# Attention and feed-forward layer on 8 cores: projection weights in one space, a smaller first phase, and another order of rotation, transfers and scores

## What was changed

The query, key and value weights share one space, so that each weight tile is split by one instruction of ScalarE and one of VectorE. The x tiles have eight buffers in place of four. The first phase projects one key and one query tile (k0, q0); k1 is projected after it. VectorE rotates k0 and q0 after one tile of `w_second` in place of five. The first two tiles go out and come in ahead of the loads of `w_late`; the edge tables are loaded ahead of the later tiles' transfers. The projections of v1, q2 and v2 stand between the first score units, v3 between the first scores by key. Counts of spare matmuls and the order of `wo` and scale loads change too.

```diff
--- before.py
+++ after.py
@@ -61,12 +61,13 @@
 GU_ROWS = COPIES[2] + GROUPS
 SZ, DOWN_Z = GROUPS * 2 * INNER // P, IT * HID // P
 
-X_RING = 4
+X_RING = 8
 W_RING = 3
 WO_RING = 4
 W_PARTS = 2 * W_RING
 Q_FROM = (0, 1, 3, KV_HEADS)
 W_GROUPS = (("w_first", KV + P), ("w_second", KV + 2 * P), ("w_late", HID - Q_FROM[2] * P))
+W_AT = (0, KV + P, 2 * KV + 3 * P)
 W_LOADS = len(W_GROUPS) * KT
 W_SLOT = max(width for _, width in W_GROUPS)
 FIRST_PAIRS = 3
@@ -125,18 +126,19 @@
 
 
 
-ROPES = (("k", 0), ("q", 0), ("k", 1)) + tuple(("q", n) for n in range(1, KV_HEADS))
+ROPES = (("k", 0), ("q", 0), ("q", 1), ("k", 1)) + tuple(("q", n) for n in range(2, KV_HEADS))
 FIRST_ROPES = 5
 ROPE_AT = {tile: r for r, tile in enumerate(ROPES)}
 FIRST_BANK = {("k", 0): 6, ("k", 1): 7, ("v", 0): 3, ("v", 1): 4, ("v", 2): 7, ("v", 3): 6, ("q", 0): 5, ("q", 1): 2, ("q", 4): 6}
-FIRST_ORDER = (("k", 0), ("q", 0), ("k", 1))
-THEN_ORDER = (("q", 1), ("v", 0), ("v", 1), ("q", 2))
+FIRST_ORDER = (("k", 0), ("q", 0))
+THEN_ORDER = (("k", 1), ("q", 1), ("v", 0))
+BESIDE_SCORES, FILLS_BEHIND = (("v", 1), ("q", 2), ("v", 2)), (4, 10, 14, 16, 16, 12)
 Q_BANK = 5
 AHEAD = 4
 
 
 
-IDLE_FIRST, IDLE_ROWS, IDLE_BIAS, IDLE_TURN, IDLE_GROUP = 10, {5: 5, 6: 11}, 12, (11, 4), 4
+IDLE_FIRST, IDLE_ROWS, IDLE_BIAS, IDLE_TURN, IDLE_GROUP = 10, {2: 4, 5: 4}, 6, (11, 4), 4
 WO_FROM = 4
 OUT_FROM = 5
 OUT_TILES = {5: (0, 1), 6: (2, 3, 4), 7: (5,)}
@@ -297,8 +299,7 @@
         sem = lambda name: ctx.enter_context(nc.semaphore(name))
 
 
-        wq_space = sb("wq_space", [P, 2 * KT * HID], F16)
-        kv_space = sb("kv_space", [P, 2 * KT * 2 * KV], F16)
+        w_space = sb("w_space", [P, 2 * KT * QKV], F16)
         x_space = sb("x_space", [P, 2 * 2 * PER_KV * PROBS + 2 * KT * SEQ], F16)
         w_in = sb("w_in", [P, max(W_PARTS * W_SLOT, WO_RING * HID)], F32)
         q_stack = sb("q_stack", [P, HEADS * T], F16)
@@ -311,9 +312,8 @@
             piece = piece if dt is F16 else piece.bitcast(dt)
             return piece.rearrange(pattern, **sizes) if pattern else piece
 
-        wq = [view(wq_space, a * KT * HID, KT * HID, F16, "p (k n) -> p k n", k=KT) for a in range(2)]
-        wo = wq
-        wkv = [view(kv_space, a * KT * 2 * KV, KT * 2 * KV, F16, "p (k n) -> p k n", k=KT) for a in range(2)]
+        w16 = [view(w_space, a * KT * QKV, KT * QKV, F16, "p (k n) -> p k n", k=KT) for a in range(2)]
+        wo = [view(w_space, a * KT * HID, KT * HID, F16, "p (k n) -> p k n", k=KT) for a in range(2)]
         sz = sb("sz", [P, 2 * INNER], F16)
         x_in = [view(x_space, s * 2 * SEQ, SEQ, F32) for s in range(X_RING)]
         x_at = 2 * 2 * PER_KV * PROBS
...
@@ -489,13 +489,17 @@
         def flat(table):
             return table.rearrange("g n -> (g n)").rearrange("(p n) -> p n", p=P)
 
-        def w_pieces(n):
-
-            group = n // KT
-            queries = slice(Q_FROM[group] * P, Q_FROM[group + 1] * P)
-            if group == len(W_GROUPS) - 1:
-                return ((wq, queries, 0),)
-            return (wkv, slice(group * KV, (group + 1) * KV), 0), (wq, queries, KV)
+        def w_columns(n):
+
+            at = W_AT[n // KT]
+            return slice(at, at + W_GROUPS[n // KT][1])
+
+        def columns(kind, n):
+
+            if kind == "v":
+                return slice(W_AT[1], W_AT[1] + KV)
+            at = W_AT[0] + P + n * P if kind == "k" else W_AT[1] + KV + (n - 1) * P if n else W_AT[0]
+            return slice(at, at + P)
 
         block = ctx.enter_context(nc.Block())
 
@@ -568,41 +572,46 @@
             for kt in range(KT):
                 load_x(kt)
                 load_w(kt)
-                if kt == KT - 2:
-                    sp.dma_start(rot[:, :], d["rot"]).then_inc(rot_in, 16)
+            sp.dma_start(rot[:, :], d["rot"]).then_inc(rot_in, 16)
             for n in range(KT, 2 * KT):
                 load_w(n)
             sp.dma_start(ks[96:128, :, :], d["indicator"]).then_inc(const_in, 16)
             sp.dma_start(c16[:, :], d["c16"]).then_inc(const_in, 16)
             sp.dma_start(c32[:, :], d["c32"]).then_inc(const_in, 16)
             sp.dma_start(ident32[:, :], d["ident32"]).then_inc(const_in, 16)
-            for n in range(2 * KT, W_LOADS - 2):
-                load_w(n)
             for r in range(2):
                 send_out(r)
             for r in range(2):
                 send_in(r)
+            for n in range(2 * KT, 2 * KT + 3):
+                load_w(n)
+            send_out(2)
+            send_out(3)
+            send_in(2)
+            for s in range(2):
+                sp.dma_start(edge_diag[s][:, :, :, :].rearrange("p j n w -> p (j n w)"), d["edge0"]).then_inc(edge_in, 16)
+            for n in range(2 * KT + 3, W_LOADS - 2):
+                load_w(n)
+            send_in(3)
             for n in range(W_LOADS - 2, W_LOADS):
                 load_w(n)
-            for r in range(2, FIRST_ROPES):
-                send_out(r)
-                send_in(r)
-            for s in range(2):
-                sp.dma_start(edge_diag[s][:, :, :, :].rearrange("p j n w -> p (j n w)"), d["edge0"]).then_inc(edge_in, 16)
+            send_out(4)
+            send_in(4)
             load_sz()
 
             for r in range(FIRST_ROPES, len(ROPES)):
                 send_out(r)
+                if r == len(ROPES) - 1:
+                    for kt in range(WO_RING, WO_RING + 2):
+                        load_wo(kt)
                 send_in(r)
                 if ROPES[r] in (("q", 4), ("q", 5)):
                     for kt in range(2):
                         load_wo(2 * (ROPES[r][1] - 4) + kt)
-                if ROPES[r] == ("q", 6):
-                    send_sz()
-                    sp.dma_start(scales[:, :], d["scales"]).then_inc(scales_in, 16)
-            for t in range(TILES):
-                for kt in range(2):
-                    load_wo(WO_RING + 2 * t + kt)
+            send_sz()
+            sp.dma_start(scales[:, :], d["scales"]).then_inc(scales_in, 16)
+            for kt in range(WO_RING + 2, KT):
+                load_wo(kt)
             for k in range(IT // 2):
                 load_zeros(k)
             for h in range(2):
@@ -674,10 +683,11 @@
             nc.gpsimd.memset(ones[:, :], 1.0).then_inc(pool_set, 1)
             nc.gpsimd.memset(nothing[:, :], 0.0).then_inc(pool_set, 1)
             pool.wait_ge(rot_in, 16)
-            for r in range(1, FIRST_ROPES):
+            for r in range(1, FIRST_ROPES - 1):
                 rotate(r)
             pool.wait_ge(const_in, 64)
             edges(0)
+            rotate(FIRST_ROPES - 1)
             for g in range(KV_HEADS):
                 for tile in turned_beside(g):
                     rotate(ROPE_AT[tile])
@@ -756,9 +766,7 @@
 
                 s, kt = n % W_PARTS, n % KT
                 act.wait_ge(w_loaded[s], 16 * (n // W_PARTS + 1))
-                for w16, to, at in w_pieces(n):
-                    last = copy(w16[0][:, kt, to], w_part[s][:, at:at + to.stop - to.start], scale=W_SCALE)
-                last.then_inc(w_hi, 1)
+                copy(w16[0][:, kt, w_columns(n)], w_part[s][:, 0:W_GROUPS[n // KT][1]], scale=W_SCALE).then_inc(w_hi, 1)
 
             for kt in range(KT):
                 s, use = kt % X_RING, kt // X_RING
@@ -792,29 +800,32 @@
                 act.wait_ge(v_ready, t + 1)
                 copy(v[:, t, :], bank[FIRST_BANK["v", t]][:, 0:KV]).then_inc(v_read, 1)
 
-            for n in range(KT, 2 * KT):
+            for n in range(KT, KT + 4):
                 high_w(n)
-            for r in range(2):
-                rotated_hi(r)
-            for n in range(2 * KT, 2 * KT + 2):
+            rotated_hi(0)
+            for n in range(KT + 4, KT + 6):
+                high_w(n)
+            rotated_hi(1)
+            for n in range(KT + 6, 2 * KT):
                 high_w(n)
             rotated_hi(2)
             take_v(0)
-            high_w(2 * KT + 2)
+            high_w(2 * KT)
+            high_w(2 * KT + 1)
+            rotated_hi(3)
             take_v(1)
-            rotated_hi(3)
-            high_w(2 * KT + 3)
-            rotated_hi(4)
-            high_w(2 * KT + 4)
+            for n in range(2 * KT + 2, 2 * KT + 5):
+                high_w(n)
             take_v(2)
-            for n in range(2 * KT + 5, W_LOADS):
-                high_w(n)
 
             for g in range(KV_HEADS):
                 act.wait_ge(bias_turned, g + 1)
                 for half in range(2):
                     copy(qs[96:128, PER_KV * g + 2 * half:PER_KV * g + 2 * half + 2, :],
                          bias_t[96:128, half * 2 * T:(half + 1) * 2 * T].rearrange("p (j n) -> p j n", j=2)).then_inc(bias_in, 1)
+                if g == 0:
+                    for n in range(2 * KT + 5, W_LOADS - 1):
+                        high_w(n)
                 for tile in turned_beside(g):
                     rotated_hi(ROPE_AT[tile])
                 if g >= WO_FROM:
@@ -830,7 +841,10 @@
```

(88 more changed lines are left out.)

## What the kernel has to compute

```python
q = (x @ wq.T)   # 32 heads of 32
k = (x @ wk.T)   # 8 kv heads of 32
v = (x @ wv.T)
q = q * cos + rotate_half(q) * sin
k = k * cos + rotate_half(k) * sin
scores = einsum('bhqd,bhkd->bhqk', q, repeat(k, 4)) / sqrt(32)
chunk_max = causal_masked(scores).reshape(b, 32, s, 32, 16).max(-1)
_, topk_idx = top_k(chunk_max, 8)
# a key is allowed if causal and (its 16-key chunk is one of the 8, or it is
# among the first 128 keys, or among the 128 most recent)
attn = softmax(where(allowed, scores, NEG))
x = layernorm(x + (attn @ v) @ wo.T)
gate = silu(x @ dequantize(gate_w, gate_s, gate_z, 128))   # 1024 x 3584
up = x @ dequantize(up_w, up_s, up_z, 128)
x = layernorm(x + (gate * up) @ dequantize(down_w, down_s, down_z, 128))
```

## Where the time went without the edit

| | us |
|---|---|
| time, median of 3 runs | 331.09 (329.01 to 331.39) |
| the profiled execution's own time | 327.93 |
| its span on the slowest core | 326.1 |
| TensorE busy | 297.9 (91%) |
| VectorE busy | 255.0 (78%) |
| ScalarE busy | 224.2 (69%) |
| GpSimd busy | 152.3 (47%) |

### Profiler output for the unedited kernel

The page is one execution under the profiler, slowest core; times in us unless marked ns, Lnnn a source line. Parts: engine busy times, 40 slices in busy tenths (PEclk is TensorE's granted clock), DMA queues, the critical chain, the costliest instruction groups (busy, mean ns, idle before and its releaser), DMA issues.

```text
span 326.1 us, 7242 instructions; the slowest of 8 cores (321.4 to 326.1 us)
## 1 busy us (share of the span) xinstructions
PE 297.9 (91%) x2745; PEld 229.3 (70%) x2745; DVE 255.0 (78%) x551; ACT 224.2 (69%) x516; POOL 152.3 (47%) x162
## 2 busy tenths in 40 slices
PE   8876979698998998999999999999999999999980
PEld 2432866485775665453698888888888888888870
DVE  2667658488799998975777888888888888888884
ACT  4654333135658888331679999989898888888881
POOL 4003650146247444402922968565656574647322
PEclk9999999799999999999999999999999999999996
DMA  7999664402577361999999999999999999500003
GB/s 184 274 280 252 196 169 97 139 0 72 161 241 167 70 265 20 162 205 195 187 196 198 195 180 200 192 201 183 201 194 188 213 189 201 131 1 2 0 2 130
DMA packets 19443, 51.64 MB, mean 158 GB/s; under 512 B 2328, under 2 KB 10136, under 8 KB 17560
## 3 DMA queue, kind: packets, MB, share of 16 engines
q0 software_dynamic: 2016, 22.02, 37.7%
q1 hardware_dynamic: 16960, 27.84, 31.0%
q10 hardware_dynamic: 432, 1.31, 1.3%
HBM read 70.27 MB, written 2.91 MB: 224 GB/s over the span
## 4 chain that ended last, share of the span: by engine, by line
PE 67%; DMA 14%; DVE 9%; SPq 3%; POOL 2%; issue 2%; ACT 1%; POOLq 0%; DVEq 0%; ACTq 0%
PE bank L1172 30%; PE bank L1187 15%; PE bank L917 8%; PE bank L1022 4%; DMA k_turned<-rope_stage 3%; DMA q_turned<-rope_stage 2%; DMA w_in<-w_first 2%; SPq L529 2%; DMA w_in<-w_second 2%; DMA x_space<-xT 2%; PE bank L1156 2%; PE bank L1003 2%; PE bank L977 2%; DVE chunk_max L1282 1%; DMA edge_diag<-edge 1%
## 5 line engine op out<-in xcount | busy, mean ns | idle before, releaser
L878 ACT ACTIVATE bank<-bank,scales_in_sbuf 128x256 f32<-128x256 f32 x318 | 128.8, 444 | 15.6 <-PE bank L1172 4.7
L1462 DVE TENSOR_TENSOR bank<-bank,scales_in_sbuf 128x512 f32<-128x512 f32 x173 | 119.9, 698 | 25.2 <-PE bank L1172 19.0
L1172 PE MATMUL bank<-q_stack,x_space 128*128 128x256 f16 x384 | 52.9, 273 | 0.1
L828 ACT ACTIVATE x_space<-bank 128x512 f32<-128x512 f32 (+2 forms) x48 | 24.7, 525 | 23.5 <-PE bank L1006 15.0
L1172 PEld LDWEIGHTS bank<-q_stack,x_space 128*128 128x128 f16 x384 | 37.1, 98 | 5.1 <-DVE bank L1462 0.4
L722 POOL CAST rope_stage<-k_stack 128x256 f16<-128x256 f32 x28 | 11.1, 395 | 58.5 <-PE bank L1187 40.8
L1172 PE MATMUL bank<-q_stack,wq_space 128*128 128x256 f16 x256 | 35.1, 272 | 0.0
L917 PE MATMUL bank<-x_space,wq_space 128*128 128x256 f16 x192 | 28.6, 279 | 4.1 <-DVE wq_space L1240 4.1
L1282 DVE TENSOR_REDUCE chunk_max<-bank 128x32 f32<-128x512 f32 x32 | 21.5, 684 | 8.5 <-PE bank L979 8.1
L917 PEld LDWEIGHTS bank<-x_space,wq_space 128*128 128x128 f16 x192 | 18.3, 100 | 13.1 <-DVE wq_space L1240 6.5
L1172 PEld LDWEIGHTS bank<-q_stack,wq_space 128*128 128x128 f16 x256 | 24.9, 98 | 3.1
(11 more groups left out here) (138 smaller groups left out, 584.9 us busy)
## 6 DMA issues: line engine op xcount, KB each, us to landing
x_space<-w POOLq DMA_DIRECT2D x6, 1536.0 KB, 25.2
w_in<-z_rows SPq DMA_DIRECT2D x14, 512.0 KB, 29.4
wq_space<-w POOLq DMA_DIRECT2D x4, 1536.0 KB, 21.5
w_in<-woT SPq DMA_DIRECT2D x8, 512.0 KB, 5.4
slot_space<-w POOLq DMA_DIRECT2D x2, 1536.0 KB, 17.4
kv_space<-w POOLq DMA_DIRECT2D x2, 1536.0 KB, 19.4
w_in<-w_late SPq DMA_DIRECT2D x8, 320.0 KB, 5.4
x_space<-xT SPq DMA_DIRECT2D x8, 256.0 KB, 5.7
```

Of the source, the lines that this page charges most:

```text
L828: nc.scalar.activation(probs[g % 2][:, heads[0]:heads[-1] + 1, at:to], bank[ST_BANKS[unit % 2]][:, 0:len(heads) * width].rearrange("p (j n ...
L878: last = nc.scalar.activation(part, part, ACT.Copy, scale=by[:, half:half + 1])
L1172: last = nc.tensor.matmul(halves[chain(i)][:, half, :], weights(i)[:, half * HID + g * P:half * HID + (g + 1) * P], x1s[a][:, g, :], start ...
L1462: nc.vector.tensor_tensor(halves[b], halves[b], over_tokens(by), ALU.mult).then_inc(dve_took, 1)
```

## Expected

Up to about 80 us it took the first key and query tile's chain, then the edge table, as binding; -7 + 3 + 2.6 + 1 - 2.9 - 1.3 gave about -4.7, perhaps -5.5: 325.9 us, range 321.5 to 330.5.

## Timing with the edit

Change in run time: +1.2%.

The change made the kernel slower: 334.28 us median (333.04 to 335.18) against 330.51 us (329.01 to 331.39, now four runs), a ratio of 1.0116 with a 95% interval of 1.0061 to 1.0171. Whatever the kernel, in some executions the cores of a die show a lower granted clock (mostly 0.90 against 0.98) and take some per cent longer; times and ratios leave these out, and where one was profiled, only its other cores are read. The profiled execution took 334.81 us, and its slowest core (core 0) has a span of 332.9 us.

The account below looks back on a forecast made before the run.

Parts of the forecast that it names:

- The step that failed: From first score to turned bias: 12.3 us for 9.3 before, as 72 projection matmuls stand between score units instead of 36.
- the term for work: Between first score and turned bias: 36 more projection matmuls, at 2.78 us per 24, give back 3 us.
- the term for clock: TensorE idling some 3 to 4 us before the scores may cost about 1 us of clock.
- The first transfers: Chain bringing first key and query tile through DRAM: k0 leaves near 27, scores start near 37.5, about 7 us gained.
- The edge table: Needed by the first masked score: issued near 42, there when needed, 2.9 us of TensorE's wait gained.
- 1.3 us of clock gained: Behind the edge table's vanished wait: some 1 to 1.5 us of clock gained, summed as 1.3.
- 2.6 us for v3: v3's projection moves behind the first turned bias, giving back a further 2.6 us there.
- The sum passed on: Attention groups and then an always busy TensorE shift by the summed gain, about 4.7, perhaps 5.5 us.
- The way to the other side: Groups 0 to 2: VectorE binds, query tile 2 late; takes back all and 2 us more, about 333 us; slower 0.07.

## Afterwards

### Why the prediction was wrong

The prediction was 325.9 us, in a range of 321.5 to 330.5, with 0.66 on faster and 0.07 on slower; the kernel took 334.28 us, 1.2% slower than before. Stages are given below by three marks on TensorE, as means of the eight cores of a profiled execution: the first score, the first turned bias (the chosen mask of the first kv head, transposed), and the second one.

**Main cause, shown.** The change moves the loads of the late query weights back: the first three behind the first transfers, the next three behind the transfers of q1 and k1 and the edge tables as well, where the queue waited 6.7 us for the rotated k1. On ScalarE, though, three late weight tiles are split ahead of the copy of v2. A tile asked for at 47.3 us landed at 54.3, ScalarE waited 8.09 us for it, and TensorE, whose v2 product was done at 51.4 us, waited 4.71 us for the copy before it could turn the first bias (the bias and v2 share a bank):

```profile
54.32 1.48 ACT L754 ACTIVATE w_space<-w_in 128x640 f16<-128x640 f32 x2 [8.09 <-DMA w_in<-w_late]
55.70 0.36 ACT L754 ACTIVATE v<-bank 128x256 f32<-128x256 f32 x1
```

With the one copy put ahead of the three tiles and nothing else altered, the wait was 0.47 us and the kernel took 329.59 us, 0.9932 of the kernel before (0.9882 to 0.9982), where the whole change has 1.0116 (1.0061 to 1.0171). With all six loads put ahead of the transfers again and ScalarE's order left, the wait was 0.5 us as well, but the scores started 6.8 us later and the kernel took 335.30 us. Loads and order make the fault together.

**The step that failed.** The prediction put 12.3 us from the first score to the first turned bias, for 9.3 before, by counting TensorE's matmuls alone; it followed no wait of ScalarE there. Measured: 19.9 us. Taken away one after the other, the 10.6 us more are these. With the copy moved, it took 14.2 us: 5.7 us were the wait for v2's copy and the six slow spare matmuls behind it. With spare matmuls in the gap before the scores as well, it took 12.2 us: 2.0 us were the lower clock behind the gap. The 2.9 us that are left are work. In the changed kernel itself the clock's part is hidden behind the copy: with the gap filled and the copy left, the first turned bias came only 0.7 us sooner and the time did not fall (334.60 us). So the term for work had the right size, the term for clock was 1 us and measured 2.0, and the largest term was missing.

The right size of the work term needs more than the reason given. At the price that the prediction names, 2.78 us for 24 matmuls, the 36 more projection matmuls are 4.2 us and not 3; the change also takes six spare matmuls out of this stretch (12 took 2.75 us before, 6 take 1.47 us at full clock), which makes 2.9 us.

**The first transfers: right in kind, half the size.** k0 was to leave at 27 us and left at 27.6 to 28.6; the scores were to start at 37.5 us and started at 37.4 to 39.4 (mean 38.4). The gain of 7 us holds for the one core whose rows were read (44.67 to 37.72 us), the latest of the eight before; over all cores it was 42.4 to 38.4 us, 4.0 us. Of two forecasts that rest on one core's timeline, the absolute time after came within 1 us of the mean and the difference did not.

**The edge table: the wait went, and the net gain agrees in part by luck.** The wait of 2.9 us (2.4 to 3.4 on the eight cores) is gone. The prediction added 1.3 us of clock gained and took off 2.6 us for v3, net 1.6 us. The stretch from the first to the second turned bias went from 15.8 to 14.4 us, 1.4 us. But with the copy of v2 moved and nothing else, the same stretch took 15.5 us, and TensorE waited in it for the copy of the turned bias or for a row maximum, up to 2.5 us on a core, which it does not in the changed kernel. So part of the 1.4 us is owed to the delay ahead of the stretch. In the kernel before, with only the loads of the edge tables moved up, the wait was gone, but two cores of eight then waited up to 5.3 us for a query tile; the stretch took 14.2 us, against 14.6 us in the unchanged kernel on that chip, and the times allow no verdict.

**The sum passed on, as predicted.** The terms forecast add up to 4.6 us gained at the second turned bias; measured were 5.1 us lost (67.5 to 72.6 us). Of this difference of 9.7 us, 3.0 us arose ahead of the scores (4.0 us gained for 7), 6.6 us in the stretch to the first turned bias, and 0.2 us in the next stretch, up to rounding. The 5.1 us were 4.7 us at the end of attention (153.97 to 158.64 us), and the time grew by 3.8 us; the moved copy took the end of attention back to 153.5 us.

**The way to the other side was misplaced.** The prediction's rival was that VectorE would bind the first heads and that query tile 2 would come late to its scores, about 333 us. That this lies near the measured 334.28 us is luck: the late weights were at fault, but through ScalarE's fixed order and a shared bank. The same tiles bind next: with the copy moved and the gap filled, the first bias was turned 1.9 us sooner, yet ScalarE copied it out only behind two late tiles, TensorE waited 3.80 us for that on the slowest core, and the kernel took 330.8 us (ratio 0.9993, 0.9950 to 1.0036), no better than with the moved copy alone.

**The clock.** TensorE's granted clock was 0.83, 0.83 and 0.69 of full speed from 30 to 60 us, beside idle gaps of 4.87 and 4.71 us, where before it was 1.00; the six spare matmuls of 512 columns took 2.74 us in a stretch at the lower level (1.2 GHz) and 1.47 us at the higher (2.4 GHz). A single matmul of 512 columns took 0.63 us at the lower level and 0.38 at the higher. Less that last one, five starts lie in 2.74 - 0.63 = 2.11 us, 0.42 us each, and in 1.47 - 0.38 = 1.09 us, 0.22 us each. The Trainium skill, "TensorE: Matmul & The Clock Gate", Part 1, says that the array runs at half rate unless activity releases the throttle, and gives for 512 columns 426.7 ns from start to start when cold and about 216 ns when warm; the trace agrees. Filling the first gap brought the granted clock from 40 to 50 us back to 1.00 and left the time at 334.60 us, because TensorE then waited 5.7 to 7.5 us for v2's copy. A faster stretch ahead of a wait that something else ended was worth nothing here.

**What stays open.** In the changed kernel's profile, TensorE waits for feed-forward weights on five cores, 4.4 us in total on the slowest one:

```profile
PE bank L1190 <- DMA w_space<-w: 2.3, 3, 1.5
PE bank L1190 <- DMA x_space<-w: 2.1, 1, 2.1
```

The first profile of the kernel before has no such wait on any core, and a second one has 3.1 us on one core. All profiled variants had them on some cores, also the one faster than the kernel before. They can be part of why single spans differ by more than the medians (326.1 to 332.9 us against 3.8 us), and are not shown to belong to the change. In these stretches the DMA share is 0.98 to 1.03 (core 0, 160 to 240 us). The Trainium skill, "HBM Reference", says in its specifications that the two cores of a pair share their memory's bandwidth; no run here tells whether that decides which core waits. Open is also where the kernel with the moved copy gains its 0.7% over the kernel before: the end of attention came only 0.5 us sooner, and the interval reaches from 0.2% to 1.2%. And it was not tried whether the fourth to sixth late tile, asked for ahead of the transfers of q1 and k1, would spare both this wait and the next one.

### What to carry to other kernels

When loads are moved back on one queue, go through every engine that takes its work in a fixed order and look at what stands behind the instruction that consumes the load; here a 0.36 us copy behind a late tile cost more than the change gained elsewhere. Look also at what the queue itself waits for ahead of a load: three tiles stood behind a transfer that waited 6.7 us for its data. Cost a stretch by the last wait in it, on each engine, and not by the work of the busiest. Take a difference between two schedules from several cores where cores differ: here the one core that was read promised 7 us and the mean gave 4.

### What the runs showed of the hardware that was not expected

- The cores of one chip, running the same program in the same execution, started their first scores at 40.3 to 44.7 us before the change, a spread of 4.3 us; after it, 37.4 to 39.4 us.
- The eight loads of `w_late` (320 KB each) took 5.4 us from issue to landing in the kernel before and 7.1 us in the changed one (medians on the page of the slowest core). The one that mattered took 7.01 us; issued beside it were two edge loads ahead and two more weight tiles behind.
- A transfer took about twice as long with loads issued right ahead of it. With six late loads issued in the 3 to 4 us ahead, the rotated k0 (256 KB) took 7.8 to 8.9 us from issue to landing on the eight cores. With the loads behind it, it took 4.0 to 4.7 us. In the kernel before, where the same six loads also stood ahead but were issued over 7.8 us (core 6), it took 4.1 to 5.1 us.
